# A gate relayout cut into 62 transfers, building products evacuated two pairs at a time, and copies issued from SyncE

**Profiler page.** The page is one execution under the profiler, slowest core; times in us unless marked ns, Lnnn a source line. Parts: engine busy times, 40 slices in busy tenths (PEclk is TensorE's granted clock), DMA queues, the critical chain, the costliest instruction groups (busy, mean ns, idle before and its releaser), DMA issues.

```text
span 12542.4 us, 313216 instructions
## 1 busy us (share of the span) xinstructions
PE 9263.1 (74%) x91622; PEld 6560.9 (52%) x91622; DVE 7132.8 (57%) x31691; ACT 4949.8 (39%) x11416; POOL 8663.9 (69%) x8537
## 2 busy tenths in 40 slices
PE   0788888808888888888888875777767777577776
PEld 0566666603444444444444443666656666466666
DVE  4677777703998888888888886222222222422222
ACT  0444444400888888788888884000000000100000
POOL 1677777710677777777777775777767777377776
PEclk9999999955999999999999998888888888688888
DMA  6332222296655555555555556999989999499998
GB/s 171 99 87 83 86 86 85 86 61 89 221 212 202 212 207 207 204 210 208 205 207 206 211 203 235 302 310 308 307 276 309 306 303 311 135 310 308 305 306 267
DMA packets 1594602, 2647.99 MB, mean 211 GB/s; under 512 B 482034, under 2 KB 1308015, under 8 KB 1576751
## 3 DMA queue, kind: packets, MB, share of 16 engines
q1 hardware_dynamic: 1015891, 2280.18, 52.1%
q0 software_dynamic: 273696, 285.66, 9.0%
q10 hardware_dynamic: 303536, 64.49, 4.7%
HBM read 1714.77 MB, written 952.34 MB: 213 GB/s over the span
## 4 chain that ended last, share of the span: by engine, by line
POOL 45%; issue 18%; ACT 9%; PE 7%; DMA 7%; ACTq 6%; DVE 5%; SPq 1%; POOLq 1%; DVEq 0%
POOL rows L579 44%; ACT wide L679 7%; DMA rows<-table,idx_now 6%; ACTq L773 3%; PE bank L875 2%; ACT rows L662 2%; PE bank L817 1%; ACTq L669 1%; PE bank L854 1%; ACTq L672 1%; PE bank L844 1%; DVE hot L1182 1%; DVE hot L1183 1%; DVE hot L1181 1%; DMA wide<-agg 1%
## 5 line engine op out<-in xcount | busy, mean ns | idle before, releaser
L579 POOL DMA_INDIRECT rows<-table,idx_now x8425 | 8568.8, 1017 | 3372.6 <-issue 3185.3
L854 PE MATMUL bank<-wide,hs 128*64 128x128 f32 (+1 forms) x57624 | 3597.2, 279 | 325.9 <-DMA wide<-a_dram 216.1
L875 PE MATMUL bank<-hot 128*128 128x392 f32 x8192 | 3074.2, 514 | 879.0 <-ACT wide L679 723.5
L854 PEld LDWEIGHTS bank<-wide,hs 128*64 128x64 f32 x57624 | 3168.5, 150 | 711.1 <-issue 410.8
L679 ACT COPY wide<-bank 128x392 f32<-128x392 f32 x4096 | 2882.8, 871 | 9.5 <-PE bank L875 9.2
L1153 DVE COPY idx_now<-idx_all 128x5 int32 (+1 forms) x1685 | 330.4, 196 | 3997.3 <-DMA rows<-table,idx_now 3995.7
L875 PEld LDWEIGHTS bank<-hot 128*128 128x128 f32 x8192 | 1389.0, 191 | 2202.1 <-DVE hot L1183 1236.8
L844 PE MATMUL bank<-rows,pick 128*64 128x64 f32 (+1 forms) x16850 | 1396.9, 233 | 1136.2 <-DMA rows<-table,idx_now 1134.4
L844 PEld LDWEIGHTS bank<-rows,pick 128*64 128x64 f32 x16850 | 1192.3, 145 | 1662.4 <-issue 1325.7
L668 ACT COPY summed<-bank 64x64 f32<-64x64 f32 (+1 forms) x1685 | 375.5, 223 | 3635.4 <-PE bank L848 3428.4
L1183 DVE TENSOR_SCALAR hot<-iota_row,rec 128x196 f32<-128x196 f32 x4096 | 1579.6, 386 | 0.0
(11 more groups left out here) (147 smaller groups left out, 2445.6 us busy)
## 6 DMA issues: line engine op xcount, KB each, us to landing
wide<-a_dram SPq DMA_DIRECT2D x1344, 896.0 KB
a_dram<-wide SPq DMA_DIRECT2D x512, 896.0 KB
a_dram<-wide SPq DMA_DIRECT2D x512, 672.0 KB
rows<-table,idx_now POOLq DMA_INDIRECT x8425
attr<-in_edge_attr SPq DMA_DIRECT2D x103, 1024.0 KB
table<-wide SPq DMA_DIRECT2D x49, 512.0 KB, 3.2
agg<-summed ACTq DMA_DIRECT2D x1060, 16.0 KB
table<-hs SPq DMA_DIRECT2D x4, 3136.0 KB, 8.8
```

The costliest lines, as they stand in the source:

```text
L579: pool.indirect_dma_start(out=rows[:, slot, k, 0:D], out_offset=None, in_=table[h], in_offset=bass.IndirectOffsetOnAxis(ap=idx_now[:, slot ...
L854: return nc.tensor.matmul(d_acc[b][half, 0:cols], hs[:, c, :], block_c, start=(c < 2), stop=(c >= NC - 2))
L875: nc.tensor.matmul(build[j % 4][:, 0:2 * KEYS], hot_f[:, j % RING, 0:P], hot_f[:, j % RING, P:P + 2 * KEYS], start=True, stop=True).then_i ...
```

**Starting point.**

| | before |
|---|---|
| profiled execution / its span | 12544.2 us / 12542.4 us |
| hop 0, about 370 to 2520 us | DMA share 0.29 |
| 2530 to 2600 us | VectorE busy 20.28 us in 4 instructions, then idle until 2840 |
| projection, 2880 to 3130 us | TensorE busy 232.40 of 250 us at granted clock 0.51, DMA share 0.51 |
| hop 1, window 3400 to 7600 us | busy: PE 3380.40, DVE 3710.94, ACT 3395.93, POOL 3307.02 us; DMA share 0.57 |
| PSUM copy of 128x392 in hop 1 (L679) / in hop 0 (L687) | 871 ns / 488 ns |

**Task.**

```python
norm = lambda x: maximum(layernorm(x), 0)          # per node, before each layer
x = x + segment_sum(norm(x)[src], dst)                                     # hop 0
h = norm(x)                                                                # hop 1: 8 relations
x = x + segment_sum((proj[etype, src] + h_bias) * att, dst) + h @ loop_w   # proj[r] = h @ rel_w[r]
x = x + elu(A @ A @ norm(x) @ W.T + b)          # hops 2, 3: A weighted by dinv, edge_weight, dinv
gate = sigmoid(edge_attr @ ps_w.T)              # one number per edge
x = x + segment_sum(gate * (norm(x) * cj)[src], dst) * ci                  # hop 4
```

**Change tried.** The five transfers on ScalarE's queue are gone; SyncE issues the same bytes as 62 transfers, one per iteration of hop 1's three loops. `keep_pairs` waits for two products, in neighbouring PSUM banks, and copies one kind of both with each of two instructions, in runs of four neighbouring numbers; the count and size of copies stay. The three `by_start` copies are issued by SyncE, that of `w_nat` ahead of the wait for the other two sources.

```diff
-        bank = [ctx.enter_context(nc.psum_tensor(f"bank{b}", [P, 512], f32)) for b in range(8)]
+        psum = ctx.enter_context(nc.psum_tensor("bank", [P, 8, 512], f32))
+        bank = [psum[:, b, :] for b in range(8)]
...
+            def lay_gates(i, g, n):
+                sp.dma_start(gate_d[:, bass.ds(i * (g * K) + n * K, g * K)].rearrange("p (g k) -> p g k", k=K),
+                             gate_nat[bass.ds(i * (g * GE) + n * GE, g * GE)].rearrange("(g p k) -> p g k", p=P, k=K)
+                             ).then_inc(gate_laid, 16)
...
             sp.wait_ge(pads_stored, 16 * HOPS)
+            sp.dma_start(by_start[:, 2, :], overlapping(w_nat)).then_inc(starts_copied, 16)
+            sp.wait_ge(nat_stored, 32)
+            for field, of in enumerate((key_nat, row_nat)):
+                sp.dma_start(by_start[:, field, :], overlapping(of)).then_inc(starts_copied, 16)
...
                         for n, g, k, g0, k0 in phases(h):
                             with sp.Fori(0, n) as i:
+                                if h == 1:
+                                    lay_gates(i, g, g0)
                                 for b in range(k):
...
-            def keep_pair(i, k, n, j):
-                if j == 0:
+            def keep_pairs(i, k, n, j):
+                if j == 1:
                     act.wait_ge(a_stored[n % 2], i * (32 * k) + 64 * (n // 2 + 1))
                 act.wait_ge(built, i * (QUADS * k) + (BUILT_BEFORE[1] + QUADS * n + j + 1 + PRE_BUILT))
-                nc.scalar.copy(a_half[:, n % 2, :, :, 2 * j:2 * j + 2].rearrange("p w c t -> p w t c"),
-                               build[j % 4][:, 0:4 * NC].rearrange("p (w t c) -> p w t c", w=KINDS, t=2)).then_inc(a_there, 1)
+                two = psum[:, 2 + (j - 1) % 4:4 + (j - 1) % 4, 0:4 * NC].rearrange("p b (w t c) -> p w c b t", w=KINDS, t=2)
+                for w in range(KINDS):
+                    last = nc.scalar.copy(a_half[:, n % 2, w, :, 2 * j - 2:2 * j + 2].rearrange("p c (b t) -> p c b t", t=2),
+                                          two[:, w])
+                last.then_inc(a_there, 2)
...
-            act.wait_ge(nat_stored, 32)
-            for field, of in enumerate((key_nat, row_nat, w_nat)):
-                act.dma_start(by_start[:, field, :], overlapping(of)).then_inc(starts_copied, 16)
             layernorm()
...
                                         if h == 1:
-                                            keep_pair(i, k, k0 + b, j)
+                                            if j % 2 == 1:
+                                                keep_pairs(i, k, k0 + b, j)
                                             continue
...
-                    act.wait_ge(gate_stored, 64 * (GSTEPS + 1))
-                    for u in range(5):
-                        part = slice(u * G // 5 * GE, (u + 1) * G // 5 * GE)
-                        act.dma_start(gate_d[:, u * G // 5 * K:(u + 1) * G // 5 * K].rearrange("p (g k) -> p g k", k=K),
-                                      gate_nat[part].rearrange("(g p k) -> p g k", p=P, k=K)).then_inc(gate_laid, 16)
```

More of the change, by code:

```diff
@@ L405, in general_hop @@
                         gate_part(i, 1, 0)
+                if h == 1:
+                    with sp.Fori(0, IT) as i:
+                        lay_gates(i, U, 0)
+                    sp.wait_ge(gate_laid, 16 * IT)
                 sp.wait_ge(q.zeroed, n + 1)
@@ L509, in _ @@
                                 sp.wait_ge(a_stored[b], 32 * 2 * BLOCKS + 64)
+                            sp.wait_ge(gate_laid, 16 * sum(n for n, g, k, g0, k0 in phases(1)))
                     sp.wait_ge(idx_ready, BEFORE[h] + U * h + GROUPS[h] + U)
@@ L532, in _ @@
                 elif h == 3:
-                    sp.wait_ge(gate_laid, 16 * 5)
                     sp.dma_start(weight[:, :], gate_d).then_inc(edge_in, 16)
```

**Outcome.** Change in run time: +0.43%.

The kernel became slower: 12658.99 us, median of eight, beside 12602.49 us of the kernel before in the same runs, ratio 1.0043 (95% interval 1.0033 to 1.0053). The profiled execution of after has a span of 12657.6 us, 115.2 us more than that of before.

| | before | after | difference |
|---|---|---|---|
| first gather of hop 0 starts | 365.43 us | 336.79 us | -28.6 us |
| last gather of hop 0 to first gather of hop 1 | 610.5 us | 318.9 us | -291.7 us |
| hop 1: first gather to the load of its sums | 3126.82 to 7676.64, 4549.8 us | 2803.22 to 7790.51, 4987.3 us | +437.5 us |

A forecast was written before the change was run, and what follows sets the result against it. The prediction took GpSimd to bound hop 1. From 12620 us it took 275 (between hops 0 and 1), 35 (setup) and 30 (hop 1), giving 12280 us; it forecast 12270 us, range 12180 to 12350 us.

The forecast's parts named there:

- the term for hop 1: Hop 1: at most about 65 us come back, 30 us counted, because the relayout now runs there.
- The relayout's 316 us between the hops: Between hops 0 and 1: without the relayout on ScalarE's queue, its layernorm square and the projection start about 275 us earlier.
- The setup: Setup: VectorE's 36 us wait for ScalarE's first square, behind the by_start copies, mostly goes, about 35 us.
- GpSimd bounds hop 1, so that a shorter copy gives little: Hop 1: gathers and issue fill 98.5% of GpSimd's 4200 us window; only 64.6 us are waits for TensorE or VectorE.
- A DMA share of 0.57 that leaves room: Hop 1: relayout pieces take about 5 us of SyncE issue each, ahead of a block's store; the DMA share leaves room.
- The copies: Hop 1: copies of a pair fall from 870 ns towards the 488 ns of hop 0's copy with the same runs.
- The slower side that was named: Hop 1: 62 pieces stall stores and gathers, 5 plus 7 us each, some 750 us lost, about 13060 us; chance 0.03.

**Why the prediction was wrong.**

It forecast 12270 us and a faster kernel; the kernel became 0.4% slower, a side that was given a chance of 0.03. The step that failed is the term for hop 1, 30 us to be won. The relayout's pieces were put at nothing there, because a DMA share of 0.57 "leaves room", and of the two-pair copies only the length was looked at. Measured, the hop lost 437.5 us.

- **The main cause of the outcome** lies in hop 1, which grew from 4549.8 to 4987.3 us, 437.5 us, more than the 320 us that the change won before it. Two things make it, shown by undoing each alone. A piece of the relayout, 1280 runs of five numbers, delays the store of a window sum, which ScalarE must see landed, to 9.5 us: with the same relayout cut into 256 pieces, hop 1 fell by 282 us to 4705.5 us. And the two-pair copies slow the loop of TensorE and ScalarE: with copies of one pair as in the kernel before, and the 62 pieces left, hop 1 fell by 266 us to 4721.3 us. With both changed (256 pieces, one pair per copy at 495 ns) it took 4549.5 us and the kernel 0.9701 of the time before.
- **The relayout's 316 us between the hops: right.** 275 us were forecast; the gap between the last gather of hop 0 and the first of hop 1 shrank by 291.7 us.
- **The setup: right.** About 35 us were forecast; hop 0 starts 28.6 us earlier.
- **GpSimd bounds hop 1, so that a shorter copy gives little: right as far as it goes.** With copies of 495 ns instead of 870 and 256 pieces the hop moved by 0.3 us; even the 30 us counted for it were too many. What failed is what was read from it, that the hop could then only gain. The 64.6 us in which GpSimd waited for others were taken as the most that could change; they can also grow. ScalarE stood still for 4.65 us at one late store, GpSimd then for 3.55 us, and in 4200 us its waits came to 376.3 us. Not every late store reaches GpSimd: with 256 pieces and short copies of one pair ScalarE waited 176 us for stores in 3800 us, and GpSimd only 32.6 us for others.
- **"A DMA share of 0.57 that leaves room": wrong.** The share is a mean over bursts of stores. The pieces were issued right behind the four stores of a block, and what counted was the landing time of one small store on another engine's queue. It was not SyncE's issue: that took 0.8 us per piece and not the 5 us of the forecast. Nor was it one more transfer on the queue: the same bytes in 62 transfers of long rows took 293 us off the hop.
- **The copies: only the length was looked at.** That their time would fall from 870 towards 488 ns was right (483 ns). What was left out is that two copies in a row serve two banks, so that ScalarE waits for the second product. In 3800 us with 256 pieces it waits 612 us for products, with copies of one pair 160 us, and VectorE waits 493 against 143 us for TensorE. The copies are equally short there (483 and 495 ns), and the grouping costs the hop 156 us. TensorE's own waits for the copies differ less, 646 against 573 us. The loss sits in one group of edges in five, which takes 8.9 instead of 6.9 us; in it a product waits for its partner over ScalarE's work for the next group. Whether the bank that it holds is the reason stays open: with the pairs dealt to the groups in even numbers, so that no product waits over a group's end, the kernel took the same share of the time before, 0.9853 against 0.9861, but there ScalarE waited 297 instead of 27.5 us for stores. The granted clock of TensorE is no full explanation: it was 0.96 in the hop with two-pair copies and 0.97 with the copies of one pair that lost nothing (before: 0.99).
- **The slower side that was named** had the pieces stall stores and gathers together, 750 us in 62 pieces. That stores are delayed was right. It put 12 us on each piece; with the copies of before the pieces cost the hop 171 us, 2.8 us each, and with two-pair copies some 282 us, 4.5 us each. Not foreseen was the two-pair copies' own loss, 159 us with the relayout back on ScalarE's queue, nor that the two losses are more together, 437 us, than 159 and 171 us; why they are is not shown.

**What to carry to other kernels.**

Work moved out of a gap into a loop should be checked against the shortest wait in that loop that must land in order, not against the mean DMA share: beside two-pair copies the same 80,000 runs of five numbers cost 282 us in 62 bursts and nothing that shows in 256. Where a ring of banks couples two engines, a copy that serves two banks at once makes them wait for two; if the aim is a better order of writing, look first whether one bank's copy can have it alone. And when an engine is occupied to 98%, ask of every change in its loop whether the waits that it brings reach that engine: some 180 us of late stores cost the hop nothing where ScalarE was ahead of the gathers, and 171 us where it was not.

**What the runs showed of the hardware.**

- The order in which ScalarE walks a copy sets its time: one pair's 128x392 numbers, with the same runs of two numbers in SBUF, took 870 ns when all columns of one destination came before the other, and 495 ns column by column; two pairs in runs of four took 483 ns. The Trainium skill, "SBUF — State Buffer", section "Door 1: The DMA port swizzle", says that SBUF has 16-byte lines and that at least two accesses in a row to one line are needed for full bandwidth. These copies agree: two neighbours in a row were enough.
- A store of 64 rows of 65 numbers took 9.47 us to land when a transfer of 1280 runs of 20 bytes was issued on another engine's queue 4 us ahead of it; in the kernel before, no such store between 3400 and 7200 us took more than 6.7 us. The Trainium skill, "DMA: Bandwidth & Descriptors", section "Specifications", gives 512 bytes as the least transfer for full rate. That fits: the same bytes in 16 rows of 1600 bytes per piece shortened hop 1 by 293 us. No run here tries other lengths.
- How long a transfer holds the queue that issues it does not follow from its size alone: of the five transfers of 16,000 runs in a row, the first held ScalarE's queue for 0.7 us and the other four for 61 to 107 us each; the 62 pieces of 1280 runs, some 80 us apart, held SyncE's for 0.8 us each.
